# Four graph attention layers on one core: masked maximum taken as a minimum, sums and masks in deeper rings, normalization steps apart, one more set of sums on ScalarE

### Which function is being tuned?

```python
h = relu(layernorm(x)); x = x + L0(h, adj)   # and so for L1, L2, L3
# L0, one head:    softmax(where(adj == 0, -1e9, Q K^T / 8)) @ V
# L1, four heads:  scores = leaky_relu(q k^T / 8, 0.2); mask; softmax; @ v;
#                  mean over heads; leaky_relu
# L2, additive:    s = u[:, :, None, :] + v[:, None, :, :]; s = leaky(s)
#                  e = einsum('bijf,f->bij', s, a); mask; softmax; @ hp; elu
# L3, GAT:         e = leaky(src[:, :, None] + dst[:, None, :]); mask; softmax; @ Wh
#                  + h @ W_res; elu; layernorm * gamma + beta
```

### Which lines change?

- All layers: the masked maximum is taken with the scale negated and as a minimum, so that its accumulator is the negative maximum at once; the `TENSOR_SCALAR` that multiplied the maximum (line 260), and the drain ahead of it, go. The exponential takes scale -1.
- L0: both halves of the transposed probabilities are copied by ScalarE (one was VectorE's); adjacency loads have four slots instead of two, masks a ring of eight of their own instead of four, and GpSimd makes masks six units ahead instead of three.
- L1: ScalarE makes the relu of a unit ahead of the projection's part instead of behind it. L0 and L1: the steps of the normalization stand at other units, and centring and squaring are two steps.
- L2: of the 128 sets of a graph ScalarE makes 51 instead of 50, VectorE 77 instead of 78. A set is four instructions on ScalarE (line 975) or two on VectorE (line 1089).
- L3: relu is written to the two PSUM tiles of scores; the sums `base` and the masks have rings of four instead of two, and GpSimd works five units ahead instead of three; the turned output moves from two PSUM banks to the second part of `outT`, so that the next product waits for the unit before it; the norm steps stand at other units.

```diff
         self.add_halves = sb("add_halves", [P, D], F32)
-        self.rowmax = sb("rowmax", [P, 4], F32)
         self.negmax = sb("negmax", [P, 4], F32)
...
+
+def layer_norm_square(g, s, sems, done):
+
     g.wait_ge(sems["centred_ready"], done + 1)
-    nc.gpsimd.tensor_tensor(s.square[:], s.centred[:], s.centred[:], ALU.mult).then_inc(sems["square_ready"], 1)
+    s.nc.gpsimd.tensor_tensor(s.square[:], s.centred[:], s.centred[:], ALU.mult).then_inc(sems["square_ready"], 1)
...
-def masked_max(v, s, sems, logits, slot, bias_scale, out, mask):
+def masked_max(v, s, sems, logits, slot, minus_scale, out, mask):
     hold_waits(v, sems)
-    s.nc.vector.tensor_tensor_reduce(out=out, in0=logits, in1=mask, scale=1.0, scalar=-3e38, op0=ALU.add,
-                                     op1=ALU.max, accum_out=s.rowmax[:, slot:slot + 1])
-    v.drain()
-    s.nc.vector.tensor_scalar(s.negmax[:, slot:slot + 1], s.rowmax[:, slot:slot + 1], bias_scale, None,
-                              ALU.mult).then_inc(sems["logits_ready"], 1)
-
-
-def exponentials(a, s, sems, logits, probs, slot, u, scale, buffers=2, summed=True):
+    s.nc.vector.tensor_tensor_reduce(out=out, in0=logits, in1=mask, scale=minus_scale, scalar=3e38, op0=ALU.add,
+                                     op1=ALU.min, accum_out=s.negmax[:, slot:slot + 1]).then_inc(sems["logits_ready"], 1)
+
+
+def exponentials(a, s, sems, logits, probs, slot, u, buffers=2, summed=True):
...
     total = s.rowsum[:, slot:slot + 1] if summed else None
-    s.nc.scalar.activation(probs, logits, ACT.Exp, bias=s.negmax[:, slot:slot + 1], scale=scale, accum_out=total
+    s.nc.scalar.activation(probs, logits, ACT.Exp, bias=s.negmax[:, slot:slot + 1], scale=-1.0, accum_out=total
                            ).then_inc(sems["probs_ready"], 1)
...
-    LOADS = 2
-    AHEAD = 3
+    LOADS = 4
+    SLOTS = NB
+    AHEAD = 6
...
-        sems = make_sems(nc, ctx, layer, ["mask_kept0", "mask_kept1", "mask_kept2", "mask_kept3", "x_in0", "x_in1", "x_in", "relu_ready", "masked_ready", "bound_ready", "zeros_ready"]
-                         + [f"adj_in{i}" for i in range(LOADS)])
+        sems = make_sems(nc, ctx, layer, ["x_in0", "x_in1", "x_in", "relu_ready", "masked_ready", "bound_ready", "zeros_ready"]
+                         + [f"adj_in{i}" for i in range(LOADS)] + [f"mask_kept{i}" for i in range(SLOTS)])
...
-        adj32 = sb("adj32", [P, 2, N], I32) if adj_dram is not None else None
+        adj32 = sb("adj32", [P, LOADS, N], I32) if adj_dram is not None else None
+        mask_ring = sb("mask_ring", [P, SLOTS, N], BF16) if adj_dram is not None else None
...
                     sp.wait_ge(sems["mask_ready"], m + 1)
-                    sp.dma_start(s.kept_mask(m), s.mask[:, slot, :]).then_inc(sems[f"mask_kept{slot}"], 16)
+                    sp.dma_start(s.kept_mask(m), mask_ring[:, slot, :]).then_inc(sems[f"mask_kept{slot}"], 16)
...
                     load_x(b, "x_in")
-                for m in range(LOADS, MASK_SLOTS):
-                    keep_mask(m - LOADS, m - LOADS)
+                for m in range(LOADS, B * NB):
+                    keep_mask(m - LOADS, (m - LOADS) % SLOTS)
                     load(m, m % LOADS)
-                for m in range(MASK_SLOTS, B * NB):
-                    keep_mask(m - LOADS, (m - LOADS) % MASK_SLOTS)
-                    load(m, m % LOADS)
-                for i in range(LOADS):
-                    keep_mask(B * NB - LOADS + i, (i - LOADS) % MASK_SLOTS)
-                for slot in range(MASK_SLOTS):
-                    sp.wait_ge(sems[f"mask_kept{slot}"], 16 * B * NB // MASK_SLOTS)
+                for m in range(B * NB - LOADS, B * NB):
+                    keep_mask(m, m % SLOTS)
+                for slot in range(SLOTS):
+                    sp.wait_ge(sems[f"mask_kept{slot}"], 16 * B)
             else:
...
         def _(g):
-            def mask(four, i):
-
-                g.wait_ge(sems[f"adj_in{i % LOADS}"], 16 * (four * (MASK_SLOTS // LOADS) + i // LOADS) + 16)
-                wait(g, sems[f"mask_kept{i}"], 16 * four)
-                wait(g, sems["logits_ready"], STARTS + MASK_SLOTS * four + i + 1 - MASK_SLOTS)
+            def mask(b, i):
+
+                g.wait_ge(sems[f"adj_in{i % LOADS}"], 16 * (b * (SLOTS // LOADS) + i // LOADS) + 16)
+                wait(g, sems[f"mask_kept{i}"], 16 * b)
+                wait(g, sems["logits_ready"], STARTS + SLOTS * b + i + 1 - SLOTS)
                 hold_waits(g, sems)
-                nc.gpsimd.tensor_scalar(s.mask[:, i, :], adj32[:, i % LOADS, :], -MASKED, MASKED, ALU.mult, ALU.add
+                nc.gpsimd.tensor_scalar(mask_ring[:, i, :], adj32[:, i % LOADS, :], -MASKED, MASKED, ALU.mult, ALU.add
                                         ).then_inc(sems["mask_ready"], 1)
...
                 for n in range(U):
-                    if n == 1:
+                    if n == (2 if leaky else 3):
                         layer_norm_centre(g, s, sems, next_norm(s, b), b + 2)
-                    if n == 6:
+                    if n == 4:
+                        layer_norm_square(g, s, sems, b + 2)
+                    if n == (12 if leaky else 7):
                         layer_norm_apply(g, s, sems, next_norm(s, b), par, b + 2, b * K + 2)
...
                     if not leaky and not (last_graph and n + AHEAD >= NB):
-                        mask(b * (NB // MASK_SLOTS) + (n + AHEAD) // MASK_SLOTS, (n + AHEAD) % MASK_SLOTS)
+                        mask(b + (n + AHEAD) // SLOTS, (n + AHEAD) % SLOTS)
...
                 layer_norm_centre(g, s, sems, 0, 0)
+                layer_norm_square(g, s, sems, 0)
                 layer_norm_apply(g, s, sems, 0, 0, 0, 0)
                 layer_norm_centre(g, s, sems, 1, 1)
+                layer_norm_square(g, s, sems, 1)
                 mask(0, 0)
...
                     u = b * U + n
+                    if not leaky:
+                        copy_half(a, nc.scalar.copy, s, sems, 0, u)
                     copy_half(a, nc.scalar.copy, s, sems, 1, u)
...
                         exponentials(a, s, sems, logits[:, (n + 1) % 2, :], probs[:, (n + 1) % 2, :],
-                                     (n + 1) % 4, u + 1, exp_scale)
-                    fills = steps_fills(n, project)
-                    for k in fills[:1]:
-                        high_part(b + 1, 1 - par, k)
+                                     (n + 1) % 4, u + 1)
                     if leaky and not (last_graph and n + 3 >= U):
                         relu(n + 3, u + 3)
-                    for k in fills[1:]:
+                    for k in steps_fills(n, project):
                         high_part(b + 1, 1 - par, k)
...
                     masked_max(v, s, sems, scores[n % 2], n % 4, neg_scale, logits[:, n % 2, :],
-                               s.mask[:, n % MASK_SLOTS, :])
+                               mask_ring[:, n % SLOTS, :])
...
                     u = b * U + n
-                    copy_half(v, nc.vector.tensor_copy, s, sems, 0, u)
+                    if leaky:
+                        copy_half(v, nc.vector.tensor_copy, s, sems, 0, u)
                     if n > 0:
...
                         layer_norm_mean(v, s, sems, next_norm(s, b), b + 2)
-                    if n == 2:
+                    if n == (8 if leaky else 5):
                         layer_norm_scale(v, s, sems, next_norm(s, b), b + 2)
...
     WIN = 2 * ROWS - 2
-    SCALAR_SETS = (6, 7, 6, 6, 6, 7, 6, 6)
+    SCALAR_SETS = (6, 7, 6, 6, 7, 6, 7, 6)
     VECTOR_RING, SCALAR_RING = 4, 3
...
         sems = make_sems(nc, ctx, "l2", ["vector_sets", "scalar_sets", "vector_summed", "scalar_summed", "coded", "elu_parts", "elu_exp",
-                                         "raw_turned", "x_added"])
+                                         "raw_turned", "x_added"],
+                         unused=("scores_ready", "mask_ready", "out_copied", "out_turned", "high_ready"))
         raw = sb("raw", [D, 3, D], F32)
...
                 layer_norm_centre(g, s, sems, next_norm(s, b), b + 2)
+                layer_norm_square(g, s, sems, b + 2)
                 layer_norm_apply(g, s, sems, next_norm(s, b), b % 2, b + 2, b * K + 2)
...
     K = 9
+    RING, AHEAD = 4, 5
     with ExitStack() as ctx:
...
-        sems = make_sems(nc, ctx, "l3", ["relu_ready", "base_ready", "elu_parts", "elu_exp", "elu_ready", "out_mean", "out_centred",
-                                         "out_square", "out_seed", "out_scaled", "x_done", "stored"])
+        sems = make_sems(nc, ctx, "l3", ["mask_in2", "mask_in3", "relu_ready", "base_ready", "elu_parts", "elu_exp", "elu_ready", "out_mean", "out_centred",
+                                         "out_square", "out_seed", "out_scaled", "x_done", "stored"],
+                         unused=("scores_ready", "mask_ready"))
         w = sb("w", [P, D], F32)
...
         residual = sb("residual", [P, 2, NB, D], F32)
-        relu = sb("relu", [P, 2, N], F32)
```

(84 more changed lines are left out.)

### Where does the old version spend its time?

The page is one execution under the profiler, slowest core; times in us unless marked ns, Lnnn a source line. Parts: engine busy times, 40 slices in busy tenths (PEclk is TensorE's granted clock), DMA queues, the critical chain, the costliest instruction groups (busy, mean ns, idle before and its releaser), DMA issues. The chain is left out here.

```text
span 3783.4 us, 80082 instructions
## 1 busy us (share of the span) xinstructions
PE 3194.2 (84%) x31515; PEld 1745.3 (46%) x31515; DVE 3269.9 (86%) x5325; ACT 2960.2 (78%) x3529; POOL 1014.7 (27%) x565
## 2 busy tenths in 40 slices
PE   6886988998999878889898898888988978878786
PEld 4663666665666643333333333333333323336665
DVE  7885887887888779999999999999999999966666
ACT  4554877887788758989899899888998889956555
POOL 4332555555555630000000001000000000016554
PEclk9997999999999989999999999999999999988887
DMA  6551000000000000000000000000000000001111
GB/s 180 172 183 38 18 17 17 18 18 19 18 18 15 21 13 7 10 12 10 10 10 10 10 10 10 10 10 10 11 12 10 10 10 10 10 14 52 49 51 43
DMA packets 67260, 110.69 MB, mean 29 GB/s; under 512 B 25941, under 2 KB 25944, under 8 KB 66904
## 3 DMA queue, kind: packets, MB, share of 16 engines
q1 hardware_dynamic: 66904, 105.77, 9.4%
HBM read 86.87 MB, written 18.87 MB: 28 GB/s over the span
## 5 line engine op out<-in xcount | busy, mean ns | idle before, releaser
L975 ACT ACTIVATE l_scalar_ring<-l_w,l_r 128x1024 f32<-128x1024 f32 x1600 | 1679.8, 1143 | 35.7 <-DVE l_values L1021 26.1
L1089 DVE TENSOR_SCALAR l_vector_ring<-l_w_code,l_r_code 128x2048 f32<-128x2048 f32 x1248 | 1619.2, 1362 | 3.5 <-issue 0.2
L922 PE MATMUL scores<-l_vector_ring,l_signs_code 128*32 128x512 f16 x9984 | 686.4, 396 | 194.8 <-DVE l_vector_ring L1089 193.7
L912 PE MATMUL scores<-l_scalar_ring,l_signs 128*32 128x512 f32 x6400 | 781.3, 607 | 67.7 <-ACT l_scalar_ring L975 66.7
L239 ACT COPY probs_t<-turned 128x512 f32<-128x512 f32 x512 | 293.4, 586 | 494.7 <-PE turned L198 491.5
L434 POOL TENSOR_TENSOR l_masked<-l_relu,mask 128x1024 f32<-128x1024 f32 x256 | 545.5, 2131 | 493.8 <-ACT l_relu L582 491.2
L922 PEld LDWEIGHTS scores<-l_vector_ring,l_signs_code 128*32 128x32 bf16 x9984 | 240.0, 96 | 669.8 <-DVE l_vector_ring L1089 399.2
L209 PE MATMUL outT<-probs_t,l_values 128*64 128x128 f32 x6144 | 436.6, 285 | 66.0 <-ACT probs_t L239 26.3
L198 PE MATMUL turned<-ident,l_probs 128*128 128x128 f32 x3072 | 437.7, 288 | 11.4 <-issue 7.3
L209 PEld LDWEIGHTS outT<-probs_t,l_values 128*64 128x64 f32 x6144 | 345.1, 140 | 214.6 <-DVE l_acc L665 102.4
L269 ACT ACTIVATE l_probs<-l_logits,negmax,l_bound 128x1024 f32<-128x1024 f32 x320 | 397.6, 1242 | 6.8 <-DVE negmax L260 6.8
(11 more groups left out here) (244 smaller groups left out, 3331.8 us busy)
## 6 DMA issues: line engine op xcount, KB each, us to landing
mask<-masks_kept SPq DMA_DIRECT2D x192, 256.0 KB, 2.6
l_adj<-adj SPq DMA_DIRECT2D x64, 512.0 KB, 4.4
masks_kept<-mask SPq DMA_DIRECT2D x64, 256.0 KB, 2.3
x_res<-x SPq DMA_DIRECT2D x8, 256.0 KB, 5.0
out<-x_res SPq DMA_DIRECT2D x8, 256.0 KB, 3.5
l_w_both<-L_gnn_Wq SPq DMA_DIRECT2D x2, 64.0 KB
l_w_both<-L_gnn_Wk SPq DMA_DIRECT2D x2, 64.0 KB
l_w_both<-L_gnn_Wv SPq DMA_DIRECT2D x2, 64.0 KB
```

The costliest lines, as they stand in the source:

```text
L912: last = nc.tensor.matmul(s.scores[g * ROWS:(g + 1) * ROWS, buf, half, :], signs[:, window], scalar_ring[:, at % SCALAR_RING, g, halves[ha ...
L922: last = nc.tensor.matmul(s.scores[g * ROWS:(g + 1) * ROWS, buf, half, :], signs_code[:, par, g % 2, window], parts(vector_ring[:, at % VE ...
L975: last = nc.scalar.activation(scalar_ring[:, at % SCALAR_RING, g, :], w[:, par, :], ACT.Relu, bias=r[:, par, column:column + 1])
L1089: last = nc.vector.tensor_scalar(vector_ring[:, at % VECTOR_RING, g:g + 2, :], w_code[:, par, :, :], r_code[:, par, 0, column:column + 1], ...
```

### How fast was the old version?

| | before |
|---|---|
| median of 3 runs | 3784.64 us (3781.56 to 3786.26) |
| profiled execution, its own time | 3785.15 us |
| its span in the profile | 3783.4 us |
| mean granted TensorE clock | 0.954 |
| busy: TensorE / VectorE / ScalarE / GpSimd | 84% / 86% / 78% / 27% |

### What was predicted before the run?

Each layer had its own limit: TensorE and VectorE busiest in L1, VectorE and ScalarE in L2, order of work in L3. Gains 22 + 45 + 12 + 20 = 99 us gave 3,686 us, 8 in 10 between 3,635 and 3,740.

### Did it help?

The edit saved 3.3% of the run time.

| | before | after |
|---|---|---|
| median | 3784.84 us (4 runs) | 3657.47 us (3654.63 to 3659.74, 4 runs) |
| span of the profiled execution | 3783.4 us | 3656.9 us |
| mean granted TensorE clock | 0.954 | 0.960 |

The ratio is 0.967 (95% interval 0.9659 to 0.9682): 127 us less.

What follows compares the result with a forecast made beforehand.

Steps and rivals of the forecast that it cites:

- 22 us in L2: L2: of 34 us leaving VectorE, 22 count, as units with seven sets become bound by ScalarE in places.
- 45 in L1: L1: earlier relu and missing line 260 shorten the loop; of about 69 us TensorE wait, 45 are gained.
- 12 in L0: L0: a quarter of the units, part of its start bound by loads; 12 us gained.
- 20 in L3: L3, bound by its order of work: GpSimd leaves the loop, line 260 leaves VectorE; 20 us of 435 gained.
- 20.8 us for 16 VectorE instructions: L2: one set less of a graph takes 16 of 1,248 instructions, 20.8 us of 1,619.2, off VectorE.
- 13.7 us for line 260: L2: removing line 260 saves VectorE 64 x 0.214 = 13.7 us.
- the discount for ScalarE: L2: units with seven sets become bound by ScalarE in places, so only 22 of 34 us are counted.
- part of its start bound by loads: L0: loads limit part of the start; counted within the stage's 12 us gain, with no size of its own.
- bases five units ahead and by spread norm steps: L3: these take GpSimd out of the loop; counted within the stage's 20 us of 435.
- the single output buffer: L3: TensorE now waits through it for VectorE's long norm steps; set against the gain, no separate size in the 20 us.
- The way to the slower side: ScalarE's 33.6 us lengthen L2, the single buffer adds microseconds in L3, L1 stays bound elsewhere: about 3,805 us; slower 0.03.

### Why was the prediction right in direction and range, and where its terms were not?

The forecast was 3,686 us with a range of 3,635 to 3,740, faster with 0.94; the median was 3657.47 us. Direction and range held. Four terms were summed, 22 us in L2, 45 in L1, 12 in L0 and 20 in L3, together 99; the stages gave 41.2, 53.5, 18.7 and 13.1, together 126.5.

**The main cause.** The largest single part of the change is the masked maximum taken as a minimum. Put alone into the kernel before, it made it 73 us faster on the same chip (3777.34 to 3704.45 us). Undone in the changed kernel it cost 41 us by the medians (3698.31 against 3657.47), so part of what it brings alone comes with the other changes too. It takes out an instruction of 0.15 to 0.21 us and a drain from every one of 448 units, between the maximum and the exponential that waits for it. In L0 and L1 it also makes ScalarE's exponential 90 ns shorter. The other large part is the set of sums in each graph of L2 that moved to ScalarE, 26.5 us when it was undone alone, and much of the rest lies in L1, where the order of the relu and the places of the norm steps count too.

**L2: the cause was right, the size half.** The prediction worked out 20.8 us for 16 VectorE instructions of a mean of 1.3 us and 13.7 us for line 260, and counted 22 of the 34, because units with seven sets were to become bound by ScalarE. Nothing was lost to ScalarE: the two parts are worth 14 to 15 us (line 260 and its drain, alone 15.1, undone 13.9) and 26 to 28 us (the sets, undone 26.5), and the stage fell by 41.2. The 13.7 us came near for the wrong reason: they are 64 times 0.214 us, which is the instruction of L0 and L1. In L2 and L3 it took 154 ns, and VectorE stood idle for 10.2 us before 128 of them, at the drain:

```profile
L260 DVE TENSOR_SCALAR negmax<-rowmax 128x1 f32<-128x1 f32 x128 | 19.7, 154 | 10.2 <-issue 0.4
```

For the 64 of L2 that is 9.9 and 5.1 us, 15.0 together: the drain makes up what the instruction lacks. Two further steps were off. First, the discount for ScalarE: at 51 sets a graph it is not yet needed. One set more, 52, made L2 17.7 us longer though VectorE had 18 us less to do, so ScalarE's limit was real but, with the sevens at these places, a set further on. Secondly, the 16 instructions were not average ones. VectorE's time on sets fell by 30.3 us (1619.2 to 1588.9), 1.9 us for each one removed, and the mean of the rest fell from 1362 to 1354 ns. The units with seven sets on ScalarE also moved, to the two units of a graph in which GpSimd normalizes, and there some of VectorE's sets are slow. Here is such a stretch of 6 us of the kernel before, groups (count, busy us, mean ns), beside GpSimd's centring and squaring:

```profile
L1089 DVE TENSOR_SCALAR l_vector_ring<-l_w_code,l_r_code 128x2048 f32<-128x2048 f32 x3 | 5.3, 1821 | 0.0
```

```profile
1546.63 2.07 POOL L148 TENSOR_TENSOR centred<-x_res,stat 128x512 f32<-128x512 f32 x1 [170.08 <-DVE stat L139]
1548.78 1.90 POOL L151 TENSOR_TENSOR square<-centred 128x512 f32<-128x512 f32 x1
```

1821 ns against a median of 1340. That the places of the sevens saved the further 9.5 us of VectorE's is argued from these rows; the places were not tried with the number kept.

**L1: the cause was right but was told as one loop of two parts, and it has more.** The prediction gave as causes the relu ahead of the projection's part and the missing instruction of VectorE, 45 us in all, against 53.5. Putting the relu back behind the projection's part made the stage 21.7 us longer, and so did the maximum in two steps, which brings back the instruction and the exponential's column scale. Undoing the places of the norm steps alone, which the prediction did not count in L1, made it 18.0 longer; giving the exponential a column scale again, 15.3; putting back only the VectorE instruction, 20.9. The undoings don't add: the last two together are the maximum in two steps, 21.7. So L1 did not get longer by the sum of the delays, but by 15 to 22 us whichever of them came back. All the same, no one of them brings the whole gain: with the minimum alone L1 fell by 27.9 of 53.5.

The trace shows where it goes. TensorE's wait for VectorE's copy of the output fell by 27.3 us (66.6 to 39.3, in the stage without its first 23 and last 33 us), and the rest is TensorE's own busy time, 955.8 to 930.0 us with the same instructions. Part of that is the clock, granted at 0.97 before and 0.98 after. Read in stretches of 8 us, each counted with the part of full speed that it lacked, it stood 28 and 20 us' worth below full speed. With the norm steps put back it was 33 us' worth, and with the column scale put back 30: the differences to 20 would make up 13 of 18 and 10 of 15.3 us, if all of it lengthened the stage. With the relu's order, the two-step maximum or the VectorE instruction put back it was 23 to 25, so there the clock answers for at most 3 to 5 of about 21 us. Whether a delay brings the lower clock with it, or these executions merely fell so, and why the delays don't add, was not settled.

**L0: the amount was underrated, 12 against 18.7 us.** The prediction took L0 as a quarter of L1, with part of its start bound by loads. The minimum alone brought 11.4 us in L0, about this quarter; what the prediction lacked is the 7 us above it. The loads are not the cause: with two load slots instead of four in the changed kernel, L0 took 0.4 us longer. With the copy back on VectorE it took 1.3 us less, and with the two-step maximum 1.2 more, so here too the minimum is worth little once the other changes are in. The ring of eight masks, the lead of six units and L0's norm steps were not undone, and where the 7 us come from stays open.

**L3: 20 against 13.1 us, and here the cause was wrong.** The 20 us were counted of 435; from its first own instruction L3 took 385.9. The prediction took GpSimd out of the loop by bases five units ahead and by spread norm steps, and set the single output buffer against it. With the ring of two and the lead of three put back, L3 took 365.7 us, not longer than the changed kernel's 372.8, or the 366.1 when that code of L3 ran again. What shortened L3 was the minimum: alone it took the stage from 385.9 to 367.0 us, and with the two-step maximum back the changed kernel's L3 took 387.2. Some 7 us of that spread are the clock, granted at 0.81 in the two long ones and 0.84 in the short one. The old L3 with the minimum took 373.9 us when the clock was 0.81, so 12 us are the minimum's. All other changes of L3 together came to nothing: 373.9 and 367.0 us without them, 372.8 and 366.1 with them, the first of each pair at 0.81 or 0.82 and the second at 0.84. They did remove what they aimed at: VectorE's time on the logits fell from 97.5 to 78.3 us, TensorE's wait for the copy of the output from 20.0 to 1.7. But a wait of 23.1 us for `l_z`, VectorE's reading of the output, took its place, which is the single buffer. That exchange is read from the traces; the buffer was not tried by itself.

**The way to the slower side** needed ScalarE's added 33.6 us to lengthen L2. With 51 sets of a graph on ScalarE that did not come. The run with 52 sets shows that it was near.

### What carries over to other kernels?

Before moving work between engines, shorten the short instructions that stand between one engine's result and the next engine's start: a sign and a scale folded into a reduction were worth 73 us of 3,777 here when they were the only change. Balance two engines by trying one step past the best, since here the number of sets that gained lay one step from one that lost 18 us. And in a tight loop of four engines don't sum what single changes bring: measure them undone as well as alone.

### What did the runs show of the hardware?

- ScalarE's exponential of 128x1024 takes 1242 ns with a scale from a column and 1152 ns with a constant scale. The Trainium skill, "ScalarE: Activation LUTs", section "What ACT_TABLE_LOAD costs", says that each operand read from a [128,1] column adds about 93 ns; the traces agree (90 ns, and 1245 again with the column put back).
- VectorE's masked reduction pays for its column scale too: 1284 ns against 1224 with a constant, both for 128x1024 from PSUM. The small instruction behind the maximum showed the same step, 214 ns with a column and 154 with a constant.
- VectorE beside GpSimd: the reduction of 128x1024 with both inputs in SBUF took 1226 ns in the median and up to 3202 ns, and with one input moved to PSUM never more than 1227 ns; GpSimd's own instruction there (`l_base`, two inputs in SBUF) took 2.13 us. The Trainium skill, "SBUF — State Buffer", section "SBUF: two separate sides", describes a port pair which the two engines hold in turn for a whole instruction, among others for a VectorE operation with two SBUF inputs; the trace agrees. The time so saved, 19.2 us of VectorE's, did not show in L3, which was no shorter with this and all its other changes than with the minimum alone.
